# Reading the next slot's expert numbers in the middle of layer 2 instead of ahead of it

### What does this kernel compute?

```python
probs = jax.nn.softmax(xt @ Wr + br, axis=-1)
top_p, top_idx = jax.lax.top_k(probs, 2)
weights = top_p / top_p.sum(axis=-1, keepdims=True)
xe = xn[None, :, :] * ln_g[:, None, :] + ln_b[:, None, :]
h = gelu(einsum('end,edh->enh', xe, W1) + b1[:, None, :])
y = einsum('enh,ehd->end', h, W2) + b2[:, None, :]
out = (weights[:, :, None] * sel).sum(axis=1)      # sel: the two chosen experts' rows of y
```

### Which lines change?

TensorE reads the experts of slot s+1 behind the first of the two halves of layer 2 of slot s-1 (m = 0, the first expert), not ahead of that layer. The number of reads, and everything else, stays. For the very first slot, where no layer 2 runs, the read stays behind layer 1.

```diff
-            def layer2(i, s, paired):
+            def layer2(i, s, paired, read_next=False):
                 r = s % 2
 
                 for m in range(2):
...
                     mm.then_inc(y_ready, 1)
+                    if m == 0 and read_next:
+                        read_experts(i, s + 2)
 
             def round_of_tiles(i, paired, paired_last, slots=UNROLL, first=False, last=False):
                 for s in range(slots):
                     if not (last and s == slots - 1):
                         turn_tile(i, s + 1)
                     layer1(i, s, paired)
-                    if not (last and s == slots - 1):
-                        read_experts(i, s + 1)
-                    if not (first and s == 0):
-                        layer2(i, s - 1, paired if s else paired_last)
+                    if first and s == 0:
+                        read_experts(i, 1)
+                    else:
+                        layer2(i, s - 1, paired if s else paired_last, not (last and s == slots - 1))
                 if last:
                     layer2(i, slots - 1, paired)
```

### What does the profiler show before the change?

The page is one execution under the profiler, slowest core; times in us unless marked ns, Lnnn a source line. Parts: engine busy times, 40 slices in busy tenths (PEclk is TensorE's granted clock), DMA queues, the critical chain, the costliest instruction groups (busy, mean ns, idle before and its releaser), DMA issues.

```text
span 1549.9 us, 44389 instructions
## 1 busy us (share of the span) xinstructions
PE 1247.9 (81%) x13752; PEld 1078.7 (70%) x13753; DVE 1199.9 (77%) x3621; ACT 739.0 (48%) x1472; POOL 681.5 (44%) x616
## 2 busy tenths in 40 slices
PE   2873666666766643999999999999999999999665
PEld 1342444454544433999999999999999999999654
DVE  5469999988999976888888888888887777777543
ACT  1373555645555631555555555555554444444333
POOL 0036556554656562444444444444444444444200
PEclk9975756665656655999999999999999999999866
DMA  6021232333333211221111111111111111111399
GB/s 174 30 79 58 103 103 104 101 107 99 104 101 106 85 68 37 63 71 53 48 46 45 47 46 46 45 46 48 46 45 44 38 35 38 42 40 32 114 396 358
DMA packets 94498, 127.65 MB, mean 82 GB/s; under 512 B 17178, under 2 KB 65586, under 8 KB 94456
## 3 DMA queue, kind: packets, MB, share of 16 engines
q1 hardware_dynamic: 64248, 72.00, 15.2%
q0 software_dynamic: 17280, 34.13, 6.1%
q10 hardware_dynamic: 12928, 20.97, 3.7%
HBM read 57.42 MB, written 54.65 MB: 72 GB/s over the span
## 4 chain that ended last, share of the span: by engine, by line
PE 66%; DVE 14%; issue 7%; ACT 6%; DMA 5%; POOL 1%; DVEq 1%; SPq 1%; ACTq 0%; POOLq 0%
PE banks L598 8%; PE banks L597 8%; PE banks L596 8%; PE banks L588 8%; PE banks L589 8%; PE banks L590 8%; DMA arena<-expert_out 4%; PE banks L520 3%; DVE arena L799 3%; PE banks L534 3%; ACT arena L707 2%; PE banks L550 2%; ACT arena L690 2%; DVE small L799 1%; PE banks L611 1%
## 5 line engine op out<-in xcount | busy, mean ns | idle before, releaser
L1206 POOL DMA_INDIRECT expert_out<-arena x284 | 387.2, 1363 | 472.6 <-DVE arena L802 424.7
L596 PE MATMUL banks<-weights,arena 128*128 x2272 | 399.9, 219 | 0.0
L598 PE MATMUL banks<-weights,arena 128*128 x2272 | 399.9, 219 | 0.0
L597 PE MATMUL banks<-weights,arena 128*128 x2272 | 399.9, 219 | 0.0
L1185 POOL DMA_INDIRECT sorted_rows<-arena,pos x256 | 261.8, 1023 | 291.4 <-issue 158.6
L799 DVE TENSOR_TENSOR arena<-arena 128x1024 f16<-128x1024 f32 (+2 forms) x325 | 363.0, 1117 | 11.0
L752 ACT ACTIVATE arena<-banks 128x1024 f32<-128x1024 f32 x284 | 290.8, 1024 | 127.6 <-PE banks L590 127.0
L588 PE MATMUL banks<-arena,weights 128*128 128x256 f16 (+1 forms) x1504 | 336.2, 247 | 0.0
L589 PE MATMUL banks<-arena,weights 128*128 128x256 f16 (+1 forms) x1504 | 336.1, 247 | 0.0
L590 PE MATMUL banks<-arena,weights 128*128 128x256 f16 (+1 forms) x1504 | 336.0, 247 | 0.0
L1127 DVE CAST arena<-arena 128x1024 f16<-128x1024 f32 x284 | 201.0, 708 | 136.4 <-ACT arena L752 136.4
(11 more groups left out here) (142 smaller groups left out, 1843.9 us busy)
## 6 DMA issues: line engine op xcount, KB each, us to landing
arena<-sorted_rows SPq DMA_DIRECT2D x284, 66.0 KB
arena<-in_x SPq DMA_DIRECT2D x32, 512.0 KB, 3.8
residual<-arena SPq DMA_DIRECT2D x32, 512.0 KB, 3.0
arena<-expert_out SPq DMA_DIRECT2D x32, 512.0 KB, 6.7
out<-arena ACTq DMA_DIRECT2D x32, 512.0 KB, 6.0
expert_out<-arena POOLq DMA_INDIRECT x284
residual<-in_L_ffn_W ACTq DMA_DIRECT2D x8, 512.0 KB, 10.0
sorted_rows<-arena,pos POOLq DMA_INDIRECT x256
```

What stands on the lines that cost most here:

```text
L596: pe.matmul(o, a, hi, start=False, stop=False, skip_group_check=True)
L597: pe.matmul(o, b, hi, start=False, stop=False, skip_group_check=True)
L598: return pe.matmul(o, a, lo, start=False, stop=c == FC - 1, skip_group_check=True)
L1206: pool.indirect_dma_start(tokens_dram[:, :], bass.IndirectOffsetOnAxis(ap=row_in[s][:, n, TOKEN:TOKEN + 1].bitcast(U32), axis=0), expert_o ...
```

### What were the times without the change?

| | us |
|---|---|
| median of 3 runs (1549.6 to 1552.32) | 1550.99 |
| the profiled execution | 1551.72 |
| its span in the profile | 1549.9 |
| TensorE matmul busy | 1247.9 (81%) |
| TensorE weight load busy | 1078.7 (70%) |
| VectorE busy | 1199.9 (77%) |
| ScalarE busy | 739.0 (48%) |
| GpSimd busy | 681.5 (44%) |

### What happened to the run time?

Slower: a run takes 1.8% more time than it did.

| | before | after |
|---|---|---|
| median, us | 1550.65 (4 runs, 1549.6 to 1552.32) | 1579.33 (4 runs, 1577.48 to 1580.91) |
| ratio to before | | 1.0184, 95% interval 1.0166 to 1.0201 |
| span of the profiled execution, us | 1549.9 | 1575.6 |
| paired slots, first to last start of layer 2's first matmuls | 615.7 to 1163.2: 547.5 us | 610.5 to 1190.6: 580.1 us |
| unpaired slots, the same | 1168.1 to 1450.4: 282.3 us | 1194.9 to 1477.1: 282.2 us |

The changed kernel is 28.7 us slower. The paired slots alone grew by 32.6 us, 0.34 us on average in each of 96. The unpaired slots kept their time, and what lies around the slots is about 7 us shorter in this one profile, 5.2 us of it before the first layer 2.

The account below looks back on a forecast made before the run. The prediction took TensorE to bound the slots, with the read as the loss. Unpaired slots summed to 0, paired slots lost 96 x 0.05 = 5 us, giving 1556 us, 8 times in 10 between 1547 and 1582.

Parts of the forecast that it names:

- TensorE bounds the slots, and the loss is the read: In the slots TensorE's matmuls run without a gap except behind the read; unpaired reads cost 0.50 us each, 22 us in all.
- In unpaired slots the same 0.5 us, moved to mid-layer: sum 0: Unpaired slots: matmuls ahead of the new place are as short and as many, so the same 0.5 us loss, sum 0.
- the gain that the prediction held possible: Unpaired slots: issue further ahead in layer 2's middle, half of their 22 us goes, to 1540 us; faster had chance 0.13.
- In paired slots the cover shrinks: Paired slots: the read now stands behind 25 matmuls of layer 2 lasting 1.45 us; only those issued beyond them are long.
- a loss near 0.05 us: Paired slots: expected loss per slot from the moved read, 96 x 0.05 = 5 us.
- both terms: Paired slots: at most 0.37 us lost per read, less 0.055 us for each of about seven long matmuls still ahead.
- the discount: Paired slots: each long matmul still in the covered stretch gives back 0.055 us; about seven hide the read.
- the supposed bound: Paired slots: at most 0.37 us lost each, from one paired layer 2 after a short layer 1; 36 us for 96.
- The estimate of 32 matmuls with their weight loads: TensorE's queue of 64 entries holds 32 matmuls with weight loads ahead, seven of them long, so about no loss.

### Why the time came out above the kernel before

**The main cause.** TensorE bounds the slots, and a read of the next experts holds up the issue of its matmuls. In the 96 paired slots the change moved the read from behind layer 1's matmuls, 0.11 us apart, to behind 25 matmuls of layer 2, 0.055 us apart. The matmuls already issued run out before the read and the register additions behind it are through, and TensorE loses 0.34 us in a slot on average: the paired slots went from 547.5 to 580.1 us, the kernel from 1550.65 to 1579.33. With the read of these slots alone put back, the ratio to the kernel before was 0.9999 (0.9982 to 1.0016). With the read in the middle of layer 1, where the same kinds of instruction follow it but long matmuls stand ahead, it was 1.0003 (0.999 to 1.0016).

**"TensorE bounds the slots, and the loss is the read": right.** The second half of layer 2 does wait for VectorE's split by the program, and the profile names that split for 46 of the 104 gaps listed after. With that wait half a layer earlier in the paired slots one gap came up ahead of layer 2, of 0.7 us, among 96, and with the additions alone moved the time was the same (ratio 1.006, against 1.0052 with both moved). In the unpaired slots a second load in each read of TensorE made each gap 0.37 us longer, so there too the gap ends with the read.

**"In unpaired slots the same 0.5 us, moved to mid-layer: sum 0": right.** Their 44 gaps held 14.8 us of idle time before and 14.2 after, and the stretch 282.3 and 282.2 us. The matmuls ahead of either place are equally short. So the gain that the prediction held possible, half of these slots' loss, did not come.

**"In paired slots the cover shrinks": right; "a loss near 0.05 us" in each of them: the step that failed, by its size.** The prediction took 0.37 us as the most that a read could lose there, from the one paired layer 2 that follows an unpaired layer 1 with its short matmuls, and took off nearly all of it: about seven long matmuls of layer 1 would still be ahead of the read, beyond the 25 short ones. Measured were 0.34 us, 32.6 us in place of 5. The time of 1579.33 us lies near the upper end of the range, 1547 to 1582, and the 1556 us called likeliest were 23 too low.

That the loss came out near 0.37 us is in part a coincidence, for both terms were off. The row behind the 0.37 lies in a round of six slots that the program writes out between two loops; 90 of the 96 paired slots run in a loop. Among written-out slots the changed kernel shows the discount by itself: the first five, whose layer 1 has long matmuls, lost 0.19 us each, and the last, behind the short ones of the first unpaired slot, 0.37. The long matmuls ahead gave back 0.18 us, an estimate of three at 0.055 us each, not seven; it may be fewer, as the short layer 1 also has twice as many additions between its matmuls. The slots in the loop lost 0.12 us more than the first five (0.31 against 0.19), and one in six of them 0.48, more than the supposed bound. In the kernel before the unpaired reads differ in the same way: 0.36 to 0.46 us lost in the 8 that are written out, 0.47 to 0.65 in the 36 in a loop. In a loop the place in the table and the counts of the waits are worked out from the round's number; whether that is the 0.12 us was not tested.

**What the 0.34 us are made of.** The gap is what the cover doesn't reach of the read and of the nine register additions for the second half, which stand right behind it. With the additions moved ahead of layer 2 the gap fell from 0.33 to 0.08 us. The load itself is not short either: a second one added 0.38 us to every paired slot. With the read behind only 13 of the short matmuls, and so with long ones in its cover and no additions right behind it, nothing was lost (ratio 0.9989, 0.9975 to 1.0004).

**The depth of the queue.** The Trainium skill (TensorE: Matmul & The Clock Gate, section "Architectural detail: the array is 16× 32×32, not 1× 128×128") gives TensorE's queue 64 entries. The estimate of 32 matmuls with their weight loads, seven of them long, and so of no loss, does not agree with the runs, and the measurement decides: the written-out slots give some three long ones, an estimate of 28 matmuls ahead of a read at most. With the read behind 13 short matmuls the loss was gone, from which at least some 17 were ahead. Whether the queue holds fewer than 32, or the issue hadn't filled it by then, was not told apart. The cover also fits why an unpaired read loses more than a paired one (0.50 us against 0.31 in a loop): the difference of 0.19 us is about the 0.18 by which the last paired slot, behind short matmuls alone, lost more than the first five. No run tested it.

### What carries over to other kernels?

In these runs, work of TensorE's own instruction stream (loading a register, computing addresses) was free as long as the matmuls already issued ahead of it lasted, and long matmuls lasted longer than as many short ones: put such work behind the longest ones. When a neighbouring row of the trace is to bound a loss, look whether it stands in the same kind of code: here a read in a loop lost 0.12 us more than one in a written-out round. And look at what follows the read at once: moving the next group's address work to the other side of it was worth 0.25 of 0.33 us here.

### What did the runs show of the hardware?

- A load of one value from SBUF into a TensorE register held up the issue for 0.37 to 0.38 us where nothing covered it (52.6 us for 140 added loads; 36.2 us in 96 paired slots, 16.1 in 44 unpaired).
- The nine register additions that the program has behind the read cost about 0.25 us there (a gap of 0.33 against 0.08).
- The releaser that the profile names for a gap of issue can be a coincidence: VectorE's split stood behind 46 of the 104 gaps in the changed kernel and behind 124 of 140 with the load doubled, though no gap was seen to hang on it: with that wait earlier in the paired slots nothing changed that the additions moved alone hadn't (ratio 1.0052 against 1.006), and a second load made the unpaired gaps 0.37 us longer.
- A read lost more in a loop than in written-out code: 0.31 us against 0.19 in paired slots at a granted clock of 1.00. In the loop one slot in six lost 0.17 us more than the others (0.48 against 0.31), the last layer 2 of each turn of six slots. What in the loop costs this was not tested.
